# A Mamba-2 and mixture-of-experts layer: the convolution of the preceding tokens, redistributed between the engines

## The chip, the cores and the metric

One Trainium2 chip, all 8 cores, each running the same program on its own 512 tokens without talking to the others. The metric is the device time of the slowest core in microseconds; the median of 3 runs of the kernel before is 371.92 us.

## What is computed

From `reference`, with x of shape (4, 1024, 256):

```python
xn = _layernorm(x)
x = x + _L0_attn_ref(xn, ...) + _L0_ffn_ref(xn, ...)

# _L0_attn_ref: a Mamba-2 mixer, H=32 heads of 64, G=8 groups, state 32, K=4 taps
zxbcdt = (xn @ W_in + b_in) * mup_vector          # z | xBC | dt
xBC = silu(causal_depthwise_conv(xBC, conv_w) + conv_b)
dt = softplus(dt + dt_bias);  a = exp(dt * -exp(A_log))
states = scan of  s_t = a_t * s_(t-1) + dt_t * x_t * B_t
y = states . C + D_param * x;  y = y * silu(z);  group RMS norm;  y @ W_out + b_out

# _L0_ffn_ref: shared expert (704 wide) + 8 experts (176 wide), top 2 of 8
```

## The kernel before

Each of four sequences of 1024 tokens lies on two cores. A core computes its own 512 tokens, and of the 512 preceding ones only what the state at its start needs (`carries` is zero on a core that starts a sequence). The 20 channel blocks of xBC, 128 channels by 512 tokens each, are called CONV blocks; of the preceding tokens 18 of them are needed (`NPREV`; the two blocks of C are left out, only their last 3 columns are kept).

Weights come in as fp32 and are split in the kernel into fp16 high and low halves, `split_high` on ScalarE (L982) and `split_low` on GpSimd (L1222) or VectorE (L1394, two pieces of w_x, the first of w_gu and all of w_z). Every projection is then three fp16 products.

All engines walk one list written out by hand, `MAIN` (L103 to L115). For each entry every engine does its own part, in this order and with no reordering: `("feed", p)` projects blocks 2p and 2p+1 of the preceding tokens into PSUM (TensorE, L581) and evacuates them (ScalarE, L1011 called from L1052). `("prev", p)` convolves that pair on VectorE (L1509), applies SiLU to the pair before it on ScalarE (L1028) and transposes and uses the pairs before those (L654, L661, L1037). `("split", ...)` prepares a piece of weights, `("experts", n)` is one 128-wide block of the experts' inner width: gate and up products on TensorE, SiLU on ScalarE (L1098), products on VectorE (L1601, L1607), a high part on ScalarE (L1080) and a low part on GpSimd (L1261). `("own", p)` is projection, evacuation and convolution of blocks 2p and 2p+1 of the own tokens. `("dt", i)` are the step sizes (softplus as a series) of the preceding (0) and the own (1) tokens, 16 small chained VectorE operations at 128 columns each (L1470). `("tail decay", 0)`, `("take tail", 0)` and `("weigh b", 0)` make the decayed B of the preceding tokens (L1118, L1547, L1553), for which experts_down waits in block 0 (L746).

PSUM: `a_bank`, three banks in turn, hold what ScalarE evacuates (projections, gates, transposed blocks); TensorE waits in `a_slot` for the item three before. `d_bank`, two or three banks, hold what VectorE takes.

The convolution of a block has 4 taps. `u` is a ring of `RU` = 4 input buffers of 515 columns, `acc` a ring of 4 accumulators. For the preceding tokens ScalarE writes `u` (L1016); VectorE copies the last 3 columns of `u` to `hist` (L1514), makes the last tap with the bias as a tensor_scalar (L1499) and the other three as scalar_tensor_tensor (L1501), blocks of a pair in turn; ScalarE's SiLU goes from `acc` into `xs`, another ring of 4 (L1035). For the own tokens the last tap is already made by ScalarE from PSUM (L1018), and GpSimd puts the 3 columns from `hist` ahead of each `u` (`pad`, L1248). ScalarE evacuates block n only when the convolution of block n-4 is done (s_pconv, L1057).

Of the kernel before, what the change touches and what calls it, by code (L numbers as in the profile page):

```python
# [62 lines left out]
RU = 4  # L63
LOW_X_ON_DVE = 2
# [31 lines left out]
def place(k):  # L96
# [14 lines left out]
    ("split", (WGU, 3)), ("experts", 7), ("prev", 8), ("dt", 1), ("experts", 8), ("prev", 9), ("own", 0), ("state", 0),  # L111
# [88 lines left out]
def layer_program(nc, x, w_x, w_z, w_small, w_gu, w_out, w_down, par, rows, constf, constb, c_rows, out):  # L200
    ctx = ExitStack()
    with ctx:
# [113 lines left out]
        acc = [carve(TT) for _ in range(3)] + [early(TT)]  # L316
# [16 lines left out]
        xs = [early(TT) for _ in range(2 * LAG)]  # L333
# [110 lines left out]
        s_da = Signal(sem("s_da"), ["prev", "own"])  # L444
# [107 lines left out]
        def _(pe):  # L552
# [82 lines left out]
            def prev_tail():  # L635

                pe.wait_ge(s_da.sem, s_da.at("prev"))
# [64 lines left out]
            def decay_sums():  # L702

                pe.wait_ge(s_da.sem, s_da.at("own"))
# [272 lines left out]
        def _(act):  # L977
# [33 lines left out]
            def conv_input(item, k, n, tap=False):  # L1011
# [4 lines left out]
                ins = fn(u[n % RU][:, TAPS - 1:UW], b[:, :], ACT.Identity, bias=ev_bias[:, j:j + 1], scale=ev_scale[:, j:j + 1])  # L1016
                if tap:
                    ins = fn(acc[n % RU], b[:, :], ACT.Identity, bias=tap_bias[:, k:k + 1], scale=tap_scale[:, k:k + 1])  # L1018
# [50 lines left out]
            def conv_silu(n):  # L1069
# [3 lines left out]
                fn(xbc[:, CONV_ORDER[n], :], acc[n % RU], ACT.Silu).then_inc(s_silu.sem, 1)  # L1073
# [132 lines left out]
        def _(pool):  # L1206
# [40 lines left out]

            def pad(n):  # L1248
# [26 lines left out]
            for what, p in MAIN:  # L1275
# [74 lines left out]
        def _(dve):  # L1350
# [119 lines left out]
            def steps_dt(i):  # L1470
# [390 lines left out]
```

## Time and profile before

| | |
|---|---|
| median of 3 runs | 371.92 us (371.02 to 372.02) |
| the profiled execution | 374.32 us |
| its span, slowest core (core 1) | 372.5 us (cores: 365.7 to 372.5) |
| granted TensorE clock, core 1 | 0.941 |
| busy: TensorE | 321.5 us, 86% |
| busy: VectorE | 272.6 us, 73% |
| busy: ScalarE | 200.2 us, 54% |
| busy: GpSimd | 124.6 us, 33% |

The span runs from the first to the last instruction of the program on the slowest core; the time of the execution is 1.8 us longer. Busy shares are means over stages with different limits. In rows of the trace, times are microseconds from the start of the span, PE is TensorE, DVE VectorE, ACT ScalarE, POOL GpSimd. An instruction that is held back after it has started is shown longer, not later.

### The profile page before, as it was taken

The page shows a single profiled execution, that of the slowest core. Times are in us where ns is not written, and L with a number is a line of the kernel's source. Part 1 is how long each engine was busy: PE and PEld are TensorE (multiplying, and loading weights), DVE is VectorE, ACT ScalarE, POOL GpSimd, SP SyncE. Part 2 cuts the span into 40 slices and gives each one's busy share as a digit, 9 for nine tenths or more (in the row PEclk, how much of TensorE's full clock was granted, in tenths as well). Part 3 has the DMA queues.
Part 4 walks back from the last instruction along what each step waited for, and adds up shares of the span by engine and source line. Part 5 has one row for each costly group of instructions (what it writes and reads, how often), then busy time and mean ns, then how long its engine had stood idle before and what let it go on. Part 6 is the DMA issues. An engine that isn't in the chain of part 4 may idle for free.

```text
span 372.5 us, 6608 instructions; the slowest of 8 cores (365.7 to 372.5 us)
## 1 busy us (share of the span) xinstructions
PE 321.5 (86%) x2565; PEld 209.0 (56%) x2565; DVE 272.6 (73%) x527; ACT 200.2 (54%) x363; POOL 124.6 (33%) x99
## 2 busy tenths in 40 slices
PE   0647959858499996999999799998999999997996
PEld 0517624424165653643444356886878877576985
DVE  2287389889788959979999945769899635983343
ACT  1292191383947793768785644445665567861000
POOL 1155304133532143084335233432445220445200
PEclk9966998998789999899999989998999999998999
DMA  7991520000000000001000055107110010000001
GB/s 191 327 332 71 166 75 0 0 1 2 0 3 0 2 2 1 2 1 57 2 0 0 0 139 202 31 3 255 30 30 15 19 29 0 2 0 0 2 0 56
DMA packets 7934, 19.05 MB, mean 51 GB/s; under 512 B 992, under 2 KB 5600, under 8 KB 7008
## 3 DMA queue, kind: packets, MB, share of 16 engines
q1 hardware_dynamic: 7904, 18.65, 15.8%
q8 instruction: 20, 0.33, 0.4%
q14 instruction: 10, 0.08, 0.1%
HBM read 17.59 MB, written 1.05 MB: 50 GB/s over the span
## 4 chain that ended last, share of the span: by engine, by line
PE 51%; DVE 21%; ACT 4%; issue 4%; POOL 2%; DVEq 0%; ACTq 0%; POOLq 0%
PE bank L958 7%; DVE arena L1501 6%; PE bank L570 6%; PE bank L572 6%; PE bank L571 6%; PE bank L826 5%; PE bank L820 4%; DVE xbc L1713 3%; PE bank L671 3%; PE bank L774 2%; PE bank L782 2%; PE bank L792 2%; DVE late L1501 2%; PE bank L783 2%; DVE hist L1514 1%
## 5 line engine op out<-in xcount | busy, mean ns | idle before, releaser
L1501 DVE SCALAR_TENSOR_TENSOR arena<-arena,parm 128x512 f32<-128x512 f32 x87 | 67.0, 816 | 3.1 <-ACT arena L1018 2.5
L1148 ACT ACTIVATE arena<-bank,da 128x128 f32<-128x128 f32 x128 | 36.5, 371 | 31.9 <-PE bank L783 25.1
L1016 ACT ACTIVATE arena<-bank,ev_bias,ev_scale 128x512 f32<-128x512 f32 x29 | 22.4, 780 | 31.7 <-PE bank L572 18.0
L1704 DVE SCALAR_TENSOR_TENSOR xbc<-xbc,parm,bank 128x128 f32<-128x128 f32 x64 | 19.3, 344 | 20.4 <-PE bank L826 20.1
L958 PE MATMUL bank<-gu_l,xbc 128*128 128x256 f32 x128 | 31.1, 405 | 0.0
L1261 POOL TENSOR_TENSOR arena<-arena 128x512 f16<-128x512 f32 (+1 forms) x9 | 15.3, 1696 | 39.7 <-ACT arena L1080 39.7
L1737 DVE SCALAR_TENSOR_TENSOR wd_l<-bank,gv,wd_l 128x256 f32<-128x256 f32 x32 | 13.9, 479 | 19.9 <-PE bank L958 17.8
L958 PEld LDWEIGHTS bank<-gu_l,xbc 128*128 128x128 f32 x128 | 25.8, 204 | 4.0
L570 PE MATMUL bank<-xh,gu_h 128*128 128x512 f16 (+1 forms) x68 | 26.4, 389 | 1.6 <-DVE arena L1601 1.2
L571 PE MATMUL bank<-xl,gu_h 128*128 128x512 f16 (+1 forms) x68 | 26.4, 388 | 0.0
L572 PE MATMUL bank<-xh,gu_l 128*128 128x512 f16 (+1 forms) x68 | 26.4, 388 | 0.0
L820 PE MATMUL bank<-arena 128*128 128x128 f32 x128 | 21.4, 291 | 1.8 <-DVE arena L1612 1.8
L570 PE MATMUL bank<-late,wx_h 128*128 128x512 f16 (+1 forms) x40 | 16.0, 406 | 7.7 <-DVE wx_l L1397 4.9
L1601 DVE SCALAR_TENSOR_TENSOR arena<-bank,in_scale,arena 128x512 f32<-128x512 f32 (+1 forms) x17 | 12.6, 744 | 13.1 <-issue 5.6
L1693 DVE TENSOR_TENSOR arena<-arena,bank 128x512 f32<-128x512 f32 x32 | 21.7, 681 | 0.6 <-PE bank L774 0.6
L1309 POOL TENSOR_TENSOR arena<-arena 128x512 f32<-128x512 f32 x8 | 11.1, 1386 | 31.6 <-ACT arena L1136 31.6
L826 PE MATMUL bank<-arena 128*64 128x128 f32 x256 | 21.5, 290 | 0.0
L1501 DVE SCALAR_TENSOR_TENSOR late<-late,parm 128x512 f32<-128x512 f32 x27 | 20.0, 741 | 0.0
L820 PEld LDWEIGHTS bank<-arena 128*128 128x128 f32 x128 | 17.9, 196 | 3.7 <-DVE arena L1612 2.2
L1270 POOL TENSOR_TENSOR arena<-sc,cf 128x1024 f32<-128x1024 f32 x8 | 15.2, 1902 | 13.9 <-PE bank L826 13.9
L620 PE MATMUL bank<-xbc 128*128 128x128 bf16 (+1 forms) x110 | 10.5, 256 | 10.6 <-DMA xbc<-w_x 10.5
L1261 POOL TENSOR_TENSOR late<-arena,late 128x512 f16<-128x512 f32 x8 | 12.1, 1522 | 21.8 <-ACT late L1080 21.8
(253 smaller groups left out, 824.3 us busy)
## 6 DMA issues: line engine op xcount, KB each, us to landing
xbc<-w_x SPq DMA_DIRECT2D x4, 640.0 KB, 10.6
xbc<-w_down SPq DMA_DIRECT2D x1, 2176.0 KB, 10.5
arena<-c_rows SPq DMA_DIRECT2D x32, 64.0 KB, 2.1
gu_h<-w_z SPq DMA_DIRECT2D x1, 2048.0 KB, 9.1
gu_l<-w_out SPq DMA_DIRECT2D x1, 2048.0 KB, 8.9
xbc<-w_gu SPq DMA_DIRECT2D x1, 1152.0 KB, 22.1
arena<-x SPq DMA_DIRECT2D x2, 512.0 KB, 9.0
xbc<-w_gu SPq DMA_DIRECT2D x1, 1024.0 KB, 15.1
```

Of the source, the lines that this page charges most:

```text
L570: mm(o, wh, rh, start=start, stop=False)
L571: mm(o, wh, rl, start=False, stop=False)
L572: return mm(o, wl, rh, start=False, stop=stop)
L820: mm(b[:, span(pr)], sbd[:, g, pr * P:(pr + 1) * P], crep[:, g, :], start=pr == 0, stop=False, skip_group_check=True)
L826: last = mm(b[HP * e:HP * (e + 1), span(pr)], xd[:, (4 * g + h) * HP:(4 * g + h + 1) * HP], mb[s % 2][:, span(h)], start=False, stop=True, ...
L958: last = mm(b[:, j * D:(j + 1) * D], xbc[:, n, span(2 * k + j)], wo[:, n, :], start=n == 2 * g, stop=n == 2 * g + 1)
L1016: ins = fn(u[n % RU][:, TAPS - 1:UW], b[:, :], ACT.Identity, bias=ev_bias[:, j:j + 1], scale=ev_scale[:, j:j + 1])
L1148: ins = fn(lb[s % 2][:, span(h)], b[:, span(h)], ACT.Exp, bias=da_own[:, q, 4 * g + h:4 * g + h + 1])
L1261: gp.tensor_tensor(hl[f % DOWN_LAG][0:m, :], hin[f % 2][0:m, :], hh[f % DOWN_LAG][0:m, :], ALU.subtract).then_inc(s_hl.sem, 1)
L1501: ins = v.scalar_tensor_tensor(a, uu[:, j:j + TT], w, a, ALU.mult, ALU.add)
L1693: v.tensor_tensor(mb[s % 2].rearrange("p (h i) -> p h i", h=4), lb[s % 2].rearrange("p (h i) -> p h i", h=4), acc_bank[g // 4][:, span(k)] ...
L1704: ins = v.scalar_tensor_tensor(xx, xx, d_par[:, 2 * g + k:2 * g + k + 1], b[:, span(k)], ALU.mult, ALU.add)
```

## The change

For the preceding tokens the last tap and the bias are made by ScalarE straight from PSUM, as for the own ones; the last 3 columns are copied by GpSimd, at `("prev", p)` in its order; `xs` goes, SiLU is written in place, and `acc` is one ring of 8 for the preceding and the own blocks. The step sizes of preceding and own tokens are made in one pass of 256 columns, at the place of the first one. Cut to its core (the index arguments of the own blocks change from `n % RU` to `(NPREV + n) % RACC` or `% RU` throughout, and `s_da` becomes a plain semaphore):

```diff
+RACC = 8
 MAIN:
-    ("split", (WGU, 3)), ("experts", 7), ("prev", 8), ("dt", 1), ("experts", 8), ("prev", 9), ("own", 0), ("state", 0),
+    ("split", (WGU, 3)), ("experts", 7), ("prev", 8), ("experts", 8), ("prev", 9), ("own", 0), ("state", 0),
-        acc = [carve(TT) for _ in range(3)] + [early(TT)]
+        acc = [carve(TT) for _ in range(3)] + [early(TT) for _ in range(RACC - 3)]
-        xs = [early(TT) for _ in range(2 * LAG)]
 TensorE, prev_turn:
-                    last = nc.tensor.transpose(b[:, span(q)], xs[j % (2 * LAG)][:, span(q)], ident)
+                    last = nc.tensor.transpose(b[:, span(q)], acc[j % RACC][:, span(q)], ident)
 ScalarE, conv_input:
-                if tap:
-                    ins = fn(acc[n % RU], b[:, :], ACT.Identity, bias=tap_bias[:, k:k + 1], scale=tap_scale[:, k:k + 1])
+                ins = fn(acc[n % RACC], b[:, :], ACT.Identity, bias=tap_bias[:, k:k + 1], scale=tap_scale[:, k:k + 1])
 ScalarE, prev_silu:
-                fn(xs[i % (2 * LAG)], acc[i % RU], ACT.Silu).then_inc(s_psilu, 1)
+                fn(acc[i % RACC], acc[i % RACC], ACT.Silu).then_inc(s_psilu, 1)
+            def turned(j):
+                if j >= NB:
+                    act.wait_ge(a_full.sem, a_full.at(("pxt", j)))
+                elif j >= 0:
+                    act.wait_ge(s_pbt, j + 1)
 ScalarE, prev_feed:
+                    if n == 0:
+                        act.wait_ge(s_tap, 1)
                     if n >= RU:
                         act.wait_ge(s_pconv, n - RU + 1)
+                        act.wait_ge(s_hist, n - RU + 1)
+                    turned(n - RACC)
 ScalarE, own_step:
-                    if n >= RU:
-                        act.wait_ge(s_silu.sem, s_silu.at(n - RU))
                     if n == 0:
-                        act.wait_ge(s_tap, 1)
-                        act.wait_ge(s_psilu, NPREV)
+                        act.wait_ge(s_hist, NPREV)
+                    if n < RU:
+                        act.wait_ge(s_pconv, NPREV - RU + n + 1)
+                    else:
+                        act.wait_ge(s_conv.sem, s_conv.at(n - RU))
+                    if n < RACC:
+                        turned(NPREV + n - RACC)
+                    else:
+                        act.wait_ge(s_silu.sem, s_silu.at(n - RACC))
 GpSimd, at ("prev", p):
+            def keep_ends(p):
+                for n in pair(p, NPREV):
+                    pool.wait_ge(a_done.sem, a_done.at(("pu", n)))
+                    gp.tensor_copy(hist[:, PREV_ORDER[n], :], u[n % RU][:, TT:UW]).then_inc(s_hist, 1)
 VectorE:
-                chunks = slice(i * Q, (i + 1) * Q)
-                e, series, rat, vv, a = ex[:, chunks, 0:H], exi[:, chunks, 0:H], ratio[:, chunks], v_dt[:, chunks], da[:, chunks]
+                e, series, rat, vv, a = ex[:, :, 0:H], exi[:, :, 0:H], ratio, v_dt, da[:, :, :]
 conv_taps:
-                for j in [TAPS - 1] * first + list(range(TAPS - 1)):
+                for j in range(TAPS - 1):
-                        if j == TAPS - 1:
-                            ins = v.tensor_scalar(a, uu[:, j:j + TT], w, conv_b[:, k:k + 1], ALU.mult, ALU.add)
-                        else:
-                            ins = v.scalar_tensor_tensor(a, uu[:, j:j + TT], w, a, ALU.mult, ALU.add)
+                        ins = v.scalar_tensor_tensor(a, uu[:, j:j + TT], w, a, ALU.mult, ALU.add)
 prev_conv:
-                    if n >= RU:
-                        dve.wait_ge(s_psilu, n - RU + 1)
-                    v.tensor_copy(hist[:, PREV_ORDER[n], :], u[n % RU][:, TT:UW])
```

## Rows read from the trace of the kernel before

**Rows 1.** Stretches of core 1: us, busy us (count) by engine, PEclk the granted clock

```profile
100.00:144.80 44.80, 44.80 (x379) 25.53 (x377) 36.29 (x56) 30.29 (x45) 16.40 (x9) 0.95 0.01 1
148.90:152.30 3.40, 3.40 (x38) 2.88 (x37) 3.09 (x11) 1.91 (x3) 0.00 (x0) 0.50 0.00 0
```

**Rows 2.** Waits from 99 us on: who waited for whom, us, times, longest

```profile
PE bank L570 <- DVE arena L1553: 5.3, 1, 5.3
...
PE bank L792 <- ACT xbc L1073: 2.5, 1, 2.5
```

**Rows 3.** ScalarE's timeline, 45 to 67 us: start, us, instruction, [idle before, released by]

```profile
49.73 0.78 ACT L1016 ACTIVATE arena<-bank,ev_bias,ev_scale 128x512 f32<-128x512 f32 x1 [0.35 <-PE bank L572]
...
64.84 0.78 ACT L1016 ACTIVATE arena<-bank,ev_bias,ev_scale 128x512 f32<-128x512 f32 x1 [7.45 <-DVE arena L1501]
...
66.18 0.69 ACT L1098 ACTIVATE arena<-bank,down_s 128x512 f32<-128x512 f32 x1
```

**Rows 4.** VectorE's timeline, 53 to 76 us

```profile
54.13 0.75 DVE L1601 SCALAR_TENSOR_TENSOR arena<-bank,in_scale,arena 128x512 f32<-128x512 f32 x1
...
56.54 3.97 DVE L1514 COPY hist<-arena 128x3 f32<-128x3 f32 x1
...
68.83 0.27 DVE L1514 COPY hist<-arena 128x3 f32<-128x3 f32 x2
...
69.92 4.06 DVE L1501 SCALAR_TENSOR_TENSOR arena<-arena,parm 128x512 f32<-128x512 f32 x6
```

**Rows 5.** GpSimd's timeline, 56 to 68 and 82 to 88 us

```profile
56.42 4.06 POOL L1225 TENSOR_TENSOR gu_l<-wd_h,gu_h 128x2048 f16<-128x2048 f32 x1 [11.67 <-ACT gu_h L989]
...
82.07 4.10 POOL L1225 TENSOR_TENSOR gu_l<-wd_l,gu_h 128x2048 f16<-128x2048 f32 x1 [4.02 <-ACT gu_h L989]
86.13 1.15 POOL L1261 TENSOR_TENSOR late<-arena,late 128x512 f16<-128x512 f32 x1
```

**Rows 6.** VectorE's timeline, 76 to 101 us

```profile
76.33 0.95 DVE L1475 RECIPROCAL late<-late 128x128 f32<-128x128 f32 x1
...
83.61 2.58 DVE L1514 COPY hist<-arena 128x3 f32<-128x3 f32 x1
```

**Rows 7.** VectorE's groups over the span: count, busy us, mean ns, idle before

```profile
L1514 DVE COPY hist<-arena 128x3 f32<-128x3 f32 x14 | 10.6, 786 | 0.0
...
L1480 DVE SCALAR_TENSOR_TENSOR late<-late 128x128 f32<-128x128 f32 x12 | 3.5, 292 | 0.4
...
L1447 DVE TENSOR_TENSOR late<-late,row 128x256 f32<-128x256 f32 x1 | 0.4, 426 | 0.0
```

**Rows 8.** ScalarE's timeline, 75 to 101 us

```profile
91.37 0.78 ACT L1016 ACTIVATE arena<-bank,ev_bias,ev_scale 128x512 f32<-128x512 f32 x1 [6.28 <-DVE arena L1501]
```

**Rows 9.** Timelines of VectorE and GpSimd around 120 us

```profile
120.42 4.07 DVE L1501 SCALAR_TENSOR_TENSOR arena<-arena,parm 128x512 f32<-128x512 f32 x3
...
120.14 2.48 POOL L1225 TENSOR_TENSOR wd_l<-xbc,wd_h 128x1088 f16<-128x1088 f32 x1 [1.07 <-ACT wd_h L989]
```

**Rows 10.** GpSimd's timeline, 159 to 182 us

```profile
159.61 3.44 POOL L1261 TENSOR_TENSOR arena<-arena 128x512 f16<-128x512 f32 x1 [12.40 <-ACT arena L1080]
...
167.02 0.64 POOL L1255 TENSOR_TENSOR arena<-hist,parm 128x3 f32<-128x3 f32 x1
```

**Rows 11.** Timelines of GpSimd, ScalarE, VectorE and TensorE, 125 to 149 us

```profile
135.23 4.58 POOL L1225 TENSOR_TENSOR gu_l<-xbc,gu_h 128x2304 f16<-128x2304 f32 x1 [12.62 <-ACT gu_h L989]
...
126.67 0.78 ACT L1016 ACTIVATE arena<-bank,ev_bias,ev_scale 128x512 f32<-128x512 f32 x1 [0.64 <-PE bank L572]
...
135.06 0.67 ACT L1098 ACTIVATE arena<-bank,down_s 128x512 f32<-128x512 f32 x1
...
142.43 4.05 DVE L1501 SCALAR_TENSOR_TENSOR arena<-arena,parm 128x512 f32<-128x512 f32 x6
...
136.70 0.38 PE L570 MATMUL bank<-xh,gu_h 128*128 128x512 f16 x1
...
147.69 0.39 PE L570 MATMUL bank<-xh,wx_h 128*128 128x512 f16 x1 [2.87 <-ACT out_t L1041]
```

More of the change, by code:

```diff
@@ L443, in layer_program @@
         s_route = sem("s_route")
-        s_da = Signal(sem("s_da"), ["prev", "own"])
+        s_da = sem("s_da")
+        s_hist = sem("s_hist")
         s_parts = {"cmb": sem("s_parts_cmb"), "cum": sem("s_parts_cum")}
@@ L635, in prev_tail @@
             def prev_tail():
-                pe.wait_ge(s_da.sem, s_da.at("prev"))
+                pe.wait_ge(s_da, 1)
                 b = d_slot("ptail")
@@ L702, in decay_sums @@
             def decay_sums():
-                pe.wait_ge(s_da.sem, s_da.at("own"))
+                pe.wait_ge(s_da, 1)
                 b = d_slot("sums")
@@ L1009, in exponentials, with conv_input @@
                 fn(ex, exi, ACT.Exp).then_inc(s_ex, 1)
-            def conv_input(item, k, n, tap=False):
+            def conv_input(item, k, n):
                 act.wait_ge(a_full.sem, a_full.at(item))
@@ L1072, in conv_silu @@
                 act.wait_ge(s_conv.sem, s_conv.at(n))
-                fn(xbc[:, CONV_ORDER[n], :], acc[n % RU], ACT.Silu).then_inc(s_silu.sem, 1)
+                fn(xbc[:, CONV_ORDER[n], :], acc[(NPREV + n) % RACC], ACT.Silu).then_inc(s_silu.sem, 1)
             def inner_high(f):
@@ L1251, in pad @@
                     pool.wait_ge(s_conv.sem, s_conv.at(n - RU))
-                elif n == 0:
-                    pool.wait_ge(s_pconv, NPREV)
+                else:
+                    pool.wait_ge(s_pconv, NPREV - RU + n + 1)
+                if n == 0:
+                    pool.wait_ge(s_hist, NPREV)
                     pool.wait_ge(a_done.sem, a_done.at("pc"))
-                gp.tensor_tensor(u[n % RU][:, 0:TAPS - 1], hist[:, CONV_ORDER[n], :],
+                gp.tensor_tensor(u[(NPREV + n) % RU][:, 0:TAPS - 1], hist[:, CONV_ORDER[n], :],
                                  carries.broadcast_to([P, TAPS - 1]), ALU.mult).then_inc(s_u.sem, 1)
@@ L1282, in _ @@
                     split_low(*p, s_lo[p[0]])
+                if what == "prev":
+                    keep_ends(p)
                 if what == "three banks":
@@ L1482, in steps_dt, with conv_taps @@
                 link(v.tensor_scalar(vv, vv, 0.0, None, ALU.max))
-                link(v.scalar_tensor_tensor(dt[:, chunks], series, 2.0, vv, ALU.mult, ALU.add))
-                link(v.tensor_tensor(a, dt[:, chunks], neg_a[:, :].unsqueeze(1).broadcast_to([P, Q, H]), ALU.mult))
-                v.tensor_scalar(a, a, DECAY_FLOOR, None, ALU.max).then_inc(s_da.sem, 1)
-            def conv_taps(blocks, done, first=True):
+                link(v.scalar_tensor_tensor(dt[:, :, :], series, 2.0, vv, ALU.mult, ALU.add))
+                link(v.tensor_tensor(a, dt[:, :, :], neg_a[:, :].unsqueeze(1).broadcast_to([P, Q2, H]), ALU.mult))
+                v.tensor_scalar(a, a, DECAY_FLOOR, None, ALU.max).then_inc(s_da, 1)
+            def conv_taps(blocks, done):
                 last = {}
-                for j in [TAPS - 1] * first + list(range(TAPS - 1)):
+                for j in range(TAPS - 1):
                     for k, n in blocks:
-                        uu, a = u[n % RU], acc[n % RU]
+                        uu, a = u[n % RU], acc[n % RACC]
                         w = conv_w[:, TAPS * k + j:TAPS * k + j + 1]
@@ L1590, in own_conv @@
                 if pair(p, NCONV):
-                    conv_taps([(CONV_ORDER[n], n) for n in pair(p, NCONV)], s_conv.sem, first=False)
+                    conv_taps([(CONV_ORDER[n], NPREV + n) for n in pair(p, NCONV)], s_conv.sem)
             def inner(n):
@@ L1642, in _ @@
                 if what == "dt":
-                    if p == 0:
-                        dve.wait_ge(s_neg_a, 1)
-                        link(v.tensor_scalar(neg_a[:, :], neg_a[:, :], -1.0, None, ALU.mult))
-                    steps_dt(p)
+                    dve.wait_ge(s_neg_a, 1)
+                    link(v.tensor_scalar(neg_a[:, :], neg_a[:, :], -1.0, None, ALU.mult))
+                    steps_dt()
                 if what == "take tail":
```

11 lines of the change are left out of this document (3 added, 8 removed).

## The prediction

> **What bounds the kernel now.** I read the page's busy shares first (the table above: TensorE leads, VectorE is next), then stretches, then TensorE's waits, then the timelines of the stretches that the edit touches. The shares hide that this is two programs. From 100.0 to 144.8 us TensorE is busy for all of 44.80 us, at a granted clock of 0.95 [rows 1], and also for nearly all that follows, with waits of 2.87 us at 147.69 [rows 11] and 2.5 us at L792 [rows 2]. Before 100 us it waits for the others again and again; its largest wait is the 5.3 us for L1553 [rows 2], which end near 100. So an edit to the convolution of the preceding tokens changes the time in three ways only: it moves the moment near 100 us at which TensorE is released (call the shift D1), it moves the release at 147.7 (D2), or it makes TensorE wait where it now does not.
>
> **What is removed, in sum.** VectorE loses 18 copies to `hist` (14 of them 10.6 us, mean 786 ns) [rows 7], 18 first taps, and the second pass of the step sizes. That mean is not the cost of the work. A copy of 3 columns took 3.97 us at 56.54 [rows 4], another 2.58 us at 83.61 [rows 6], both ending with a GpSimd subtraction (56.42 + 4.06; 82.07 + 4.10) [rows 5]: VectorE was held. The question is whether the taps that move up into those places are held too. They are: three L1501 took 4.07 us at 120.42 instead of 2.07, beside a GpSimd L1225 from 120.14 to 122.62 [rows 9]; and GpSimd's L1261 took 3.44 us at 159.61 [rows 10], while taps ran, where it took 1.15 at 86.13 [rows 5]. What the edit really frees per pair is two short copies, 0.2 us, and two first taps, 0.9 us: where nothing holds them, they stand between 68.83 and 69.92 [rows 4], 1.1 us. Nine pairs make 10 us of VectorE time; the rest of the rows' sum is holding, which the next instruction inherits.
>
> **What is added.** ScalarE does 18 taps more. From one evacuation at 64.84 through the next to the SiLU at 66.18 is 1.34 us [rows 3], so an activation of this shape occupies 0.67 us: 12 us in all, 1.34 per pair. (The Trainium skill, VectorE: DVE Perf Modes, section The TRN2 errata, gives a PSUM source 172 cycles plus one per column at 1.2 GHz, 0.57 us here; by it each pair would cost 1.14 us and my sum would fall by some 0.4 us. The row decides.) GpSimd does 18 copies of 3 columns; its pads of that size take 0.64 us behind a running tap [rows 10]. Two waits come with them. GpSimd waits for a block's evacuation before its copies, with tokens_low, the splits and inner_low queued behind; the order by hand has each `feed` ahead of its `prev`, so the evacuation is done before GpSimd gets there, and I cost it at nothing (were it late, the next split would be late by as much). ScalarE waits for the copy of block n-4 before it evacuates block n, with the gates and SiLUs queued behind it; the copies stand behind GpSimd's splits, and this one matters below. The ring of 8 also waits for the transposes of block n-8, which end two pairs before; it costs nothing.
>
> **The step sizes.** The first pass runs around 76 to 82 us, ahead of L1601 on VectorE. With 256 columns instead of 128, eleven one-speed operations grow by 0.133 us each (0.426 against 0.292) [rows 7], 1.5 us; four tensor_scalar by some 0.07, 0.3 us; the reciprocal, 0.95 us [rows 6], by something between 0.13 (as the others) and 0.95 (doubled). It is three times as long as its neighbours at the same width, so mostly per column: I take 0.8. Sum 2.5 us (1.9 to 2.8), all of it before L1601. The second pass, as long as the first, goes from its place behind the taps of blocks 16 and 17. I cost its removal at nothing: TensorE covers it, since from 148 on it waits for no VectorE operation until L792 [rows 2], and that wait is set by the own blocks' last taps, which are unchanged. If the cover were gone it would be worth up to 5.5 us.
>
> **D1, step by step** (shift of the same event against before):
> - Blocks 2 to 5 give ScalarE four taps more, 2.7 us, less the 0.35 us that it waited at 49.73 [rows 3]: gate 0 and the split behind it +2.3. Gate 0, its table load and SiLU 2.0 us behind the last evacuation (49.73 + 0.78), ends at 54.8 instead of 52.5, so L1601, at 54.13 today [rows 4], starts +0.7.
> - VectorE is ready for the taps of blocks 2 and 3 at 57.3 (today the copy starts at 56.54). GpSimd's 4.06 us subtraction is ready at 58.7. They exclude each other: 4.0 + 4.1 us from 57.3 end at 65.4 in either order. If GpSimd gets in between two taps, block 6 can be evacuated at 64.8; if it waits for the whole chain, the two copies behind it come last, and it is 65.6. Today 64.84 [rows 3]: -0.1 to +0.8. So the 4 us of holding are not won.
> - Two taps on ScalarE before gate 1: +1.3. Makes +1.2 to +2.1.
> - Copies and first taps gone before 69.92 [rows 4]: -1.1. Makes +0.1 to +1.0.
> - Step sizes: +2.5. L1601 of block 2 stands at +2.6 to +3.5.
> - The next GpSimd subtraction (82.07) is moved by ScalarE, +0.1 to +1.0 and two taps 1.35: 83.5 to 84.4, until 87.6 to 88.5. VectorE is ready at 86.2 to 87.1 and is held less long than today. Its six taps take 4.0 us, and 1.1 more if the L1261 queued on GpSimd gets in.
> - Block 10 is evacuated after the fifth tap, 3.4 us from the first, and after the copies behind the subtraction: 91.8 (taps first, copies at their end) to 93.1. Today 91.37 [rows 8]: +0.4 to +1.7. Two taps more, 1.3 us, stand between it and the exponential that feeds L1547 and L1553. **D1 = +1.7 to +3.1, I take +2.4.**
>
> **100 to 144.8.** TensorE is the bound; ScalarE's taps fall partly into its own waits there (0.64 us at 126.67, the like before most evacuations), and gate 7, at 135.06 today, comes about 0.75 later. TensorE takes the bank that gate 7 frees at 136.70; it would be free at 136.5 [rows 11]. Cover of 0.2 us, so nothing; if it is gone, each further us on ScalarE is one of TensorE.
>
> **D2.** TensorE stands still from 144.8 to 147.69, 1.2 us after the taps of blocks 16 and 17 end (142.43 + 4.05) [rows 11]. New: GpSimd's 4.58 us subtraction (135.23) starts 0.75 later and ends at 140.6; VectorE waits for it, then runs 4.0 us of taps. If the two L1261 behind it stay out, they end at 144.6; if both get in (1.0 us each), at 146.7. TensorE restarts at 145.8 to 147.9: D2 = -1.9 to +0.2. Near end: the pads, the nearest rows for work queued behind a GpSimd operation while a tap waits, got in after one tap [rows 10]. I take -0.3.
> The Trainium skill (SBUF — State Buffer, sections SBUF: two separate sides and Who interferes with whom) has the pair of ports as a lock held for one whole instruction; by it the L1261 would always get in after one tap, and the sum would be at the upper ends, +3.3. The trace has both: 3.44 us is longer than one tap, 0.64 us is not [rows 10].
>
> **Sum.** 2.4 - 0.3 = +2.1 us. The profiled execution took 374.32 us (span 372.5); it would take 376.4. The median of the runs is 371.92, 2.4 below it; so 374.0.
>
> **Rivals.**
> 1. No change that can be measured (a measurement of this kernel tells 0.3%, 1.1 us): D1 at its low end, 1.7, and D2 at -1.9 to -0.9. -0.2 to +0.8, about 372.3. For: both hang on GpSimd staying outside a chain of taps, as at 159.61. Chance 0.25.
> 2. Faster. The place is the wait at 147.7. If the taps of 16 and 17 end before 143.6, the whole 2.9 us go, and with them perhaps the half clock behind it: from 148.9 to 152.3 the granted clock was 0.50, the 1.2 GHz level, after TensorE's pause [rows 1]; that cost 1.7 us. 1.7 - 2.9 - 1.7 = -2.9: 369.0. Against it: the subtraction of 4.58 us ends at 140.6 and 4.0 us of taps follow; it needs ScalarE's delay to vanish too. Chance 0.16.
> 3. VectorE's taps are not held by GpSimd. Then blocks 6 and 10 come 1.7 and 3.2 us earlier and the 147.7 wait goes: about -5, 367. The held taps at 120.42 speak against it [rows 9]. Chance 0.04.
> 4. Much slower: copies late for the ring. The copies of blocks 12 and 13 stand behind the subtraction of 120.14 [rows 9]. If they also wait for the chain of taps of 14 and 15, they come at 129.8, where block 16 is evacuated at 126.67 today [rows 11]. 3.1 us on ScalarE, past the cover of 0.2 us: +2.1 + 2.9, 376.9. The pad at 167.02 is against it [rows 10]. Chance 0.12.
> The forecast has 0.43. Faster 0.20, same 0.25, slower 0.55.
>
> **Range.** The forecast's own is 372.9 to 375.3. It must take in rival 1, part of 2 and the edge of 4; TensorE's pauses move, and one stretch of half clock more or less is 1.7 us either way. 369.8 to 377.0.
>
> **What would show each step.** L1501 of blocks 2, 3 and 6, 7 with one instance of 2 to 4 us; ScalarE's evacuation of block 6 at 64.8 to 65.6, of block 10 at 91.8 to 93.1; sixteen step-size operations of 8.6 us before L1601; the wait for L1553 ending at 101.5 to 102.9; the wait before own block 1 between 1.0 and 3.1 us; VectorE about 15 us less busy (10 of the pairs, 3 of the passes, and what it is held less), ScalarE 12 more. Wrong, if block 6 is evacuated before 64, if TensorE waits anywhere from 103 to 145, or if its waits after 150 change.

## The result, and the profile after

The kernel after took 375.31 us (median of 4 runs, 374.53 to 376.13), the kernel before, beside it, 371.97 (4 runs, 371.02 to 372.37): ratio 1.0094, 95% interval 1.0064 to 1.0124, +3.3 us. Forecast were +2.1 us and 374.0. In some executions the cores of one die run at a lower granted clock than the others; those are left out of every time below (f2 had no other), and of the profiled executions of e3, f2 and k1, which are such ones, only shifts up to 150 us are read.

The page of the kernel after: busy us of each engine, its share of the span, instructions.

```profile
span 372.7 us, 6587 instructions; the slowest of 8 cores (367.3 to 372.7 us)
...
PE 322.1 (86%) x2565; PEld 208.1 (56%) x2565; DVE 260.6 (70%) x475; ACT 211.7 (57%) x381; POOL 135.5 (36%) x117
```

VectorE is 12 us less busy, ScalarE 11.5 and GpSimd 11 more. An engine at 70% has lost work, and the kernel is slower: the shares say nothing of the path. Core 5, the slowest, first, since core 1, on which the rows of before were read, turned out differently in one place. ScalarE, VectorE and GpSimd up to gate 1 (in rows of after L1017 is the evacuation, L1018 ScalarE's tap, L1517 a tap on VectorE, L1614 and L1620 are L1601 and L1607 of before, L1236 is the subtraction, L1262 the copy, L1279 the low part L1261 of before):

```profile
63.70 0.78 ACT L1017 ACTIVATE arena<-bank,ev_bias,ev_scale 128x512 f32<-128x512 f32 x1 [4.91 <-DVE arena L1517]
64.38 0.77 ACT L1018 ACTIVATE late<-bank,late 128x512 f32<-128x512 f32 x1
65.04 0.78 ACT L1017 ACTIVATE late<-bank,ev_bias,ev_scale 128x512 f32<-128x512 f32 x1
65.70 0.79 ACT L1018 ACTIVATE late<-bank,late 128x512 f32<-128x512 f32 x1
66.37 0.70 ACT L1109 ACTIVATE arena<-bank,down_s 128x512 f32<-128x512 f32 x1
...
58.42 4.58 DVE L1517 SCALAR_TENSOR_TENSOR late<-late,parm 128x512 f32<-128x512 f32 x1
...
57.83 4.62 POOL L1236 TENSOR_TENSOR gu_l<-wd_h,gu_h 128x2048 f16<-128x2048 f32 x1 [14.29 <-ACT gu_h L990]
62.40 0.65 POOL L1262 COPY hist<-arena 128x3 f32<-128x3 f32 x1
62.99 0.72 POOL L1262 COPY hist<-late 128x3 f32<-128x3 f32 x1
```

The hold that a 3-column copy had carried [rows 4] is now in a tap, 4.58 us for 0.75 us of work, and ends 0.55 us behind the subtraction (57.83 + 4.62), where the copy ended with it. Both copies get in behind it, one tap each. Block 6 is evacuated about when it was [rows 3], and two taps of ScalarE later comes gate 1. Then the step sizes. On core 5:

```profile
82.55 0.42 DVE L1503 TENSOR_TENSOR da<-dt,neg_a 128x256 f32<-128x256 f32 x1
83.01 0.29 DVE L1504 TENSOR_SCALAR da<-da 128x256 f32<-128x256 f32 x1
83.22 0.74 DVE L1614 SCALAR_TENSOR_TENSOR arena<-bank,in_scale,arena 128x512 f32<-128x512 f32 x1
84.07 0.69 DVE L1620 TENSOR_TENSOR arena<-arena,bank 128x512 f32<-128x512 f32 x1
84.67 3.42 DVE L1517 SCALAR_TENSOR_TENSOR late<-arena,parm,late 128x512 f32<-128x512 f32 x1
...
83.48 4.07 POOL L1236 TENSOR_TENSOR gu_l<-wd_l,gu_h 128x2048 f16<-128x2048 f32 x1 [6.32 <-ACT gu_h L990]
```

And on core 1:

```profile
83.34 4.30 DVE L1503 TENSOR_TENSOR da<-dt,neg_a 128x256 f32<-128x256 f32 x1
87.68 0.29 DVE L1504 TENSOR_SCALAR da<-da 128x256 f32<-128x256 f32 x1
87.89 0.74 DVE L1614 SCALAR_TENSOR_TENSOR arena<-bank,in_scale,arena 128x512 f32<-128x512 f32 x1
88.73 0.69 DVE L1620 TENSOR_TENSOR arena<-arena,bank 128x512 f32<-128x512 f32 x1
89.34 0.75 DVE L1517 SCALAR_TENSOR_TENSOR late<-arena,parm,late 128x512 f32<-128x512 f32 x1
...
83.30 4.06 POOL L1236 TENSOR_TENSOR gu_l<-wd_l,gu_h 128x2048 f16<-128x2048 f32 x1 [5.35 <-ACT gu_h L990]
```

This is the main reading. On core 5 the pass is over 0.2 us before the subtraction starts; L1614 and L1620, whose one operand is a PSUM bank, then run beside the subtraction at their usual 0.74 and 0.69 us, and only the tap behind them waits. On core 1 the pass had two instructions to go. L1503 reads two SBUF tensors, is held 4.30 us, and L1614 and L1620 run afterwards, beside nothing. Six of the eight cores went as core 1, cores 3 and 5 the other way. In the trace of before the same two operations had run beside the subtraction of 82.07 [rows 5]:

```profile
82.16 0.74 DVE L1601 SCALAR_TENSOR_TENSOR arena<-bank,in_scale,arena 128x512 f32<-128x512 f32 x1
83.01 0.69 DVE L1607 TENSOR_TENSOR arena<-arena,bank 128x512 f32<-128x512 f32 x1
```

TensorE on core 1, then on core 5 (idle before, and what ended it):

```profile
88.69 0.60 PE L725 MATMUL bank<-cmbb,cb 27*128 27x512 bf16 x1 [6.48 <-DVE arena L1614]
103.40 0.38 PE L571 MATMUL bank<-arena,wd_h 128*128 128x512 f16 x1 [3.96 <-DVE arena L1566]
```

```profile
101.42 0.58 PE L571 MATMUL bank<-arena,wd_h 128*128 128x512 f16 x1 [6.61 <-DVE arena L1566]
...
127.10 0.39 PE L571 MATMUL bank<-late,wx_h 128*128 128x512 f16 x1 [0.57 <-ACT out_t L1043]
149.27 0.39 PE L571 MATMUL bank<-xh,wx_h 128*128 128x512 f16 x1 [2.45 <-ACT out_t L1043]
```

Below, **release** is the shift against before of that restart near 100 us. The cores do not reach the changed part at the same moment, so it is counted from the start of ScalarE's first high half of w_gu (45.36 us in the trace of before, 45.37 in that of after, core 1), core by core, and averaged over the eight. The restart of before on core 1, behind the wait of 5.3 us [rows 2]:

```profile
99.78 0.58 PE L570 MATMUL bank<-arena,wd_h 128*128 128x512 f16 x1 [5.27 <-DVE arena L1553]
```

So core 1 has 103.40 - 99.78 = +3.6. The eight of the profiled execution: +3.6, +3.6, +3.9, +2.4, +3.6, +2.9, +3.6, +3.6, mean **+3.4**. From there to own block 1 (147.69 before) the mean moves by -0.1 to +3.3: a new pause of 0.57 us at 127, and a wait of 2.45 instead of 2.87 [rows 11].

Last, the cores do not end in the order in which they pass 150 us. The two that escaped the hold, cores 3 and 5, ended last, at 372.6 and 372.7 us; the six held ones ended at 367.3 to 371.7. Windows of core 4 and of core 5: length, busy us (count) of PE, PEld, DVE, ACT, POOL, granted clock, DMA share, GB/s.

```profile
150.00:216.00 66.00, 62.66 (x350) 29.20 (x351) 58.53 (x86) 48.62 (x79) 25.37 (x25) 1.00 0.03 10
250.00:260.00 10.00, 8.19 (x155) 6.82 (x153) 9.90 (x17) 6.10 (x15) 4.44 (x3) 1.00 0.82 238
```

```profile
150.00:216.00 66.00, 63.48 (x345) 29.78 (x344) 57.58 (x84) 47.21 (x76) 25.33 (x25) 0.97 0.03 10
250.00:260.00 10.00, 8.19 (x85) 6.43 (x83) 9.02 (x20) 5.85 (x15) 2.43 (x2) 0.83 0.58 147
```

Core 4 restarts at 150.8 us, 1.5 later than core 5, and ends 4.2 sooner (368.5 against 372.7): core 5 is at half clock (the 1.2 GHz level) for a part of both windows, core 4 in neither. In the second window that is worth 1.7 us (0.17 of 10 us). So the shift at 150 us and the time of the slowest core can differ by a few such stretches, on top of what the change does.

### The profile page after: what moved, and what is told of

The parts are those of the page before. It is cut to its first block, busy times and chain, and to the rows that moved or that the text cites. A ratio compares the mean times of both kernels' runs of the same rounds, so it can differ in the third digit from the quotient of the medians.

```text
span 372.7 us, 6587 instructions; the slowest of 8 cores (367.3 to 372.7 us)
## 1 busy us (share of the span) xinstructions
PE 322.1 (86%) x2565; PEld 208.1 (56%) x2565; DVE 260.6 (70%) x475; ACT 211.7 (57%) x381; POOL 135.5 (36%) x117
## 4 chain that ended last, share of the span: by engine, by line
PE 50%; DVE 20%; issue 5%; ACT 4%; POOL 2%; DVEq 0%; ACTq 0%; POOLq 0%
PE bank L959 7%; DVE late L1517 7%; PE bank L571 6%; PE bank L573 6%; PE bank L572 6%; PE bank L827 5%; PE bank L821 4%; DVE arena L1517 3%; DVE xbc L1725 3%; PE bank L775 2%; PE bank L672 2%; PE bank L783 2%; PE bank L793 2%; PE bank L784 2%; DVE arena L1614 1%
## 5 line engine op out<-in xcount | busy, mean ns | idle before, releaser
L1517 DVE SCALAR_TENSOR_TENSOR arena<-arena,parm 128x512 f32<-128x512 f32 x45 | 37.4, 874 | 3.8 <-ACT late L1018 3.8
L1017 ACT ACTIVATE arena<-bank,ev_bias,ev_scale 128x512 f32<-128x512 f32 x29 | 22.6, 780 | 28.2 <-PE bank L573 18.2
L1517 DVE SCALAR_TENSOR_TENSOR late<-arena,parm,late 128x512 f32<-128x512 f32 x42 | 35.6, 898 | 2.8 <-ACT late L1018 2.8
L959 PE MATMUL bank<-gu_l,xbc 128*128 128x256 f32 x128 | 30.2, 397 | 0.0
L571 PE MATMUL bank<-xh,gu_h 128*128 128x512 f16 (+1 forms) x68 | 27.6, 406 | 0.7 <-ACT arena L1018 0.6
L572 PE MATMUL bank<-xl,gu_h 128*128 128x512 f16 (+1 forms) x68 | 27.5, 405 | 0.0
L573 PE MATMUL bank<-xh,gu_l 128*128 128x512 f16 (+1 forms) x68 | 27.3, 401 | 0.0
L1279 POOL TENSOR_TENSOR arena<-arena 128x512 f16<-128x512 f32 (+1 forms) x9 | 14.0, 1553 | 35.4 <-ACT arena L1086 35.4
L1614 DVE SCALAR_TENSOR_TENSOR arena<-bank,in_scale,arena 128x512 f32<-128x512 f32 (+1 forms) x17 | 12.6, 743 | 20.3 <-issue 8.6
L1517 DVE SCALAR_TENSOR_TENSOR late<-late,parm 128x512 f32<-128x512 f32 x27 | 26.5, 983 | 0.0
L1279 POOL TENSOR_TENSOR late<-arena,late 128x512 f16<-128x512 f32 x8 | 13.9, 1737 | 22.2 <-ACT late L1086 22.2
```

The lines of the kernel that those rows point to most:

```text
L571: mm(o, wh, rh, start=start, stop=False)
L572: mm(o, wh, rl, start=False, stop=False)
L573: return mm(o, wl, rh, start=False, stop=stop)
L959: last = mm(b[:, j * D:(j + 1) * D], xbc[:, n, span(2 * k + j)], wo[:, n, :], start=n == 2 * g, stop=n == 2 * g + 1)
L1279: gp.tensor_tensor(hl[f % DOWN_LAG][0:m, :], hin[f % 2][0:m, :], hh[f % DOWN_LAG][0:m, :], ALU.subtract).then_inc(s_hl.sem, 1)
L1517: ins = v.scalar_tensor_tensor(a, uu[:, j:j + TT], w, a, ALU.mult, ALU.add)
```

## Experiments

Kernels measured together share their runs of before: 372.1 us for e1 to e4, 372.4 for f1, f2, g1 and after again, 371.9 for h1 to h3, 372.2 for k1 (medians). "Pass" is how the step sizes are made, "taps on ScalarE" which blocks' last taps ScalarE makes, "block 10" the shift of its evacuation. Shifts are in us against before, means over the eight cores of the profiled execution.

| kernel | pass | copies | taps on ScalarE | block 10 | release | us (executions) |
|---|---|---|---|---|---|---|
| after | one | GpSimd | all | +2.1 | +3.4 | 375.3 (4) |
| after again | one | GpSimd | all | +2.4 | +3.8 | 375.8 (4) |
| e1 | two | GpSimd | all | +0.2 | +1.6 | 373.4 (3) |
| e2 | one | GpSimd | none | +2.8 | +2.8 | 372.7 (2) |
| e3, h3 | one | VectorE | all | +2.2, +2.3 | +3.6, +3.7 | 377.0 (1), 377.3 (3) |
| e4 | one | VectorE | none | +3.3 | +3.3 | 375.5 (3) |
| f1 | two | GpSimd | none | -0.6 | -0.6 | 370.7 (7) |
| g1 | two | GpSimd | 2 to 5 | -1.5 | -1.5 | 370.6 (4) |
| h1 | two | GpSimd | 6, 7, 10, 11 | -0.1 | +1.3 | 375.2 (1) |
| h2 | two | GpSimd | 2 to 5, 12 to 17 | -1.3 | -1.3 | 370.6 (6) |
| f2 | one, split early | GpSimd | all | +1.9 | +3.2 | no time |
| k1 | one, subtraction behind it | GpSimd | all | +1.2 | +2.5 | 374.9 (4) |

**The first four: one part undone, one part alone.** e1 is after with the step sizes in two passes (the edits are cut to their core here and below; widths and waits follow):

```diff
-    ("split", (WGU, 3)), ("experts", 7), ("prev", 8), ("experts", 8),
+    ("split", (WGU, 3)), ("experts", 7), ("prev", 8), ("dt", 1), ("experts", 8),
-                e, series, rat, vv, a = ex[:, :, 0:H], exi[:, :, 0:H], ratio, v_dt, da[:, :, :]
+                chunks = slice(i * Q, (i + 1) * Q)
+                e, series, rat, vv, a = ex[:, chunks, 0:H], exi[:, chunks, 0:H], ratio[:, chunks], v_dt[:, chunks], da[:, chunks]
```

> The changed kernel with the step sizes again in two passes of 128 columns (dt 0 ahead of experts 2, dt 1 ahead of experts 8). Theory (the loss is the longer pass ahead of L1601 of block 2, 2.5 us, and the collision of its end with GpSimd's subtraction, some 1.3 us more on most cores): the release near 100 us comes 2.5 to 3.8 us earlier, time 371.9 +-1, that is the kernel before. The second pass costs nothing back. Rival (the loss is ScalarE's 18 taps, 12 us of it): 374.5 to 375.5, as changed. Rival (VectorE's relief behind block 17 was worth something): above 373.

Measured: release +1.6 instead of +3.4; the pass is 1.8 to 2.2 us of it. That is less than the 2.5 to 3.8 us expected, and the time, 373.4, lies above the expected 370.9 to 372.9. It lies where the rival of VectorE's relief had it, but not for its reason: the wait before own block 1 is 2.45 us, as in after. The second pass behind the taps of 16 and 17 costs nothing there, and taking it away gains nothing. The +1.6 that is left over before is that of ScalarE's taps less what f1 gains (below).

e2 is after with the last taps as a tensor_scalar on VectorE again:

```diff
-                ins = fn(acc[n % RACC], b[:, :], ACT.Identity, bias=tap_bias[:, k:k + 1], scale=tap_scale[:, k:k + 1])
+                if not on_dve(n):
+                    ins = fn(acc[n % RACC], b[:, :], ACT.Identity, bias=tap_bias[:, k:k + 1], scale=tap_scale[:, k:k + 1])
```

> The changed kernel with the last taps of the preceding blocks back on VectorE (tensor_scalar), the ring of 8, GpSimd's copies and the one pass kept. Theory: ScalarE's path to block 10 loses two pairs of taps, 2.7 us, VectorE's gets back 0.9 us twice or less where GpSimd held it anyway: 1 to 2 us faster than changed, 373.3 to 374.3. Rival (ScalarE's taps are the loss): 372 or less. Rival (VectorE's first taps are what counts): slower than changed, 376 or more.

Measured: block 10 later than in after (+2.8 against +2.1), the release earlier (+2.8 against +3.4), since ScalarE's two taps between them (1.3 us) are gone; no pause at 127. The time, 372.7, is below the expected 373.3 to 374.3 and lower than the release explains.

e3 is after with the copies on VectorE, at their old place:

```diff
-                if what == "prev":
-                    keep_ends(p)
+                    v.tensor_copy(hist[:, PREV_ORDER[n], :], u[n % RU][:, TT:UW]).then_inc(s_hist, 1)
```

> The changed kernel with the copies of the last columns back on VectorE, all else kept. Theory: a copy costs 0.1 us where it is free, and where GpSimd holds VectorE it takes over a hold that the tap behind it has now; ScalarE no longer waits for copies queued behind a subtraction. Within 0.7 us of the changed kernel, 374.6 to 376. Rival (the copies behind the splits are the new wait): 1 us or more faster, 374.3 or less.

Measured: 377.0 us in a single execution, above the expected 374.6 to 376; h3 below is the same kernel. e4 is before with the one pass and nothing else:

```diff
-                chunks = slice(i * Q, (i + 1) * Q)
+                chunks = slice(0, Q2)
```

> The kernel before with only the step sizes made in one pass of 256 columns at the place of the first. Theory: the pass alone moves L1601 of block 2 by 2.5 us and the release near 100 us by 2.5 to 3.6; nothing comes back behind block 17: 374.5 to 375.6. Rival (ScalarE's taps are the loss): within 1 us of before, 371 to 373. Rival (the relief is worth its 5.5 us): faster than before.

Measured: 375.5 us; the one pass alone costs as much as the whole change. VectorE, GpSimd and TensorE of its core 1:

```profile
81.82 4.21 DVE L1481 SCALAR_TENSOR_TENSOR late<-late 128x256 f32<-128x256 f32 x1
...
87.52 0.74 DVE L1601 SCALAR_TENSOR_TENSOR arena<-bank,in_scale,arena 128x512 f32<-128x512 f32 x1
...
81.69 4.06 POOL L1225 TENSOR_TENSOR gu_l<-wd_l,gu_h 128x2048 f16<-128x2048 f32 x1 [4.02 <-ACT gu_h L989]
...
149.99 0.39 PE L570 MATMUL bank<-xh,wx_h 128*128 128x512 f16 x1 [2.87 <-ACT out_t L1041]
```

The subtraction takes the lock inside the pass, on all eight cores here, and on all eight of e2 (4.21 us). The wait before own block 1 is 2.87 us, the number of before [rows 11], without a second pass.

**The copies alone, and taps by their place.** f1 is e2 with the step sizes in two passes as in e1.

> The kernel after with the last taps of the preceding blocks back on VectorE and the step sizes in two passes: what stays is the copies to hist on GpSimd and the ring of 8. From the four earlier runs (shift of TensorE's release near 100 us against before, core 1): one pass alone +3.3, with the copies on GpSimd +2.8, with the taps on ScalarE too +3.6, without the one pass +1.7. Theory (until 100 us VectorE's and GpSimd's work that excludes each other is one queue; each removed piece of it is won, each added one paid): -0.5, from the nine pairs of copies; slowest core within 0.3% of before, 371 to 372.5. Rival (the copies stand behind GpSimd's subtraction and are late for the ring): 0 to +2, and a pause of TensorE between 103 and 145 us.

Measured: release -0.6, 370.7 us, ratio 0.9963 (0.9947 to 0.9979): **faster than before**. The time is just below the expected 371 to 372.5. What f1 keeps is the copies on GpSimd and the ring of 8 together; no run has one without the other, so the gain is not divided between them.

g1 and h1 differ from f1 only in the condition that puts a tap on ScalarE:

```diff
-            return n < NPREV and (True)
+            return n < NPREV and (not 2 <= n <= 5)          # g1
+            return n < NPREV and (n not in (6, 7, 10, 11))  # h1
```

> As the copies-only kernel (step sizes in two passes, copies on GpSimd, ring of 8), with ScalarE making the last taps of blocks 2 to 5 alone, those that it makes while VectorE is still busy with the routing. Theory (a tap on ScalarE is free where VectorE's queue is the later of the two, and costs 0.67 us where ScalarE's chain of evacuation, gate and exponential is): gate 0 +2.3 but L1601/L1614 of block 0 only +0.7 as in the run after; block 6 at -0.3, gate 1 at -0.3 (it was +1.0 with the taps of 6 and 7 on ScalarE), L1614 of block 2 at -1.3, release near 100 at -1 to -1.5 against before; no pause of TensorE at 127. Slowest core 369.5 to 371.5. Rival (ScalarE's taps cost by their number, wherever they stand): 4 of 18 taps, +0.2, as the copies-only kernel or a little slower.

> The counterpart of the kernel with ScalarE's taps at blocks 2 to 5: the copies-only kernel (two passes, copies on GpSimd, ring of 8) with ScalarE making the last taps of blocks 6, 7, 10 and 11 alone, those that stand on its chains to gate 1 and to the exponential. Theory (where a tap stands decides): gate 1 at +1.1 against before, block 10 evacuated at about 0, TensorE's release near 100 at +1.4 to +1.8 (it was -0.5 without these taps, -1.2 to -1.7 with taps at 2 to 5), slowest core 372.5 to 374.5. Rival (ScalarE's taps cost by their number): release at -0.5 to -1.5, as for the four taps at 2 to 5, slowest core 370.5 to 371.5.

Measured: the same number of taps moved, release -1.5 and +1.3. ScalarE of g1, with block 6 and gate 1, and TensorE's restarts of g1, then of h1, core 1:

```profile
63.25 0.78 ACT L1020 ACTIVATE arena<-bank,ev_bias,ev_scale 128x512 f32<-128x512 f32 x1 [4.92 <-DVE arena L1532]
63.93 0.77 ACT L1020 ACTIVATE late<-bank,ev_bias,ev_scale 128x512 f32<-128x512 f32 x1
64.59 0.68 ACT L1113 ACTIVATE arena<-bank,down_s 128x512 f32<-128x512 f32 x1
...
97.29 0.58 PE L574 MATMUL bank<-arena,wd_h 128*128 128x512 f16 x1 [5.27 <-DVE arena L1581]
144.80 0.39 PE L574 MATMUL bank<-xh,wx_h 128*128 128x512 f16 x1 [2.65 <-ACT out_t L1047]
```

```profile
101.02 0.59 PE L574 MATMUL bank<-arena,wd_h 128*128 128x512 f16 x1 [6.60 <-DVE arena L1581]
```

The rival by number falls. h1's +1.3 is a little under the +1.4 to +1.8 that was expected; its one time, 375.2, is too little to weigh, and above the expected 372.5 to 374.5. g1: ratio 0.9959 (0.9943 to 0.9975), which the slowest core does not tell apart from f1; the mean over all cores of these executions does, 366.6 against 367.4 us (before 369.1, after again 371.4). f1 and g1 beat both kernels of this case.

h2 adds the taps of 12 to 17 to g1.

> As the kernel with ScalarE's taps at blocks 2 to 5, with those of blocks 12 to 17 on ScalarE as well, in the stretch in which TensorE is busy throughout. Theory (there ScalarE has about 0.2 us to spare): release near 100 unchanged at -1.2 to -1.6 against before; a pause of TensorE of about 0.6 us near 125 that the kernel without these taps has not, and the wait near 147 some 0.2 us shorter; 0.3 us or so longer than that kernel, 370.7 to 371.7. Rival (six first taps less on VectorE shorten the wait near 147 by more than the pause costs): that wait at 2 us or less, 369.5 to 370.5.

```profile
123.35 0.39 PE L574 MATMUL bank<-late,wx_h 128*128 128x512 f16 x1 [0.56 <-ACT out_t L1047]
145.51 0.39 PE L574 MATMUL bank<-xh,wx_h 128*128 128x512 f16 x1 [2.44 <-ACT out_t L1047]
```

The pause is there, 0.56 us, and the wait is 0.2 shorter, as expected; the times cannot tell the difference (370.6, ratio 0.9958, 0.9918 to 0.9999).

h3 is e3 again.

> The kernel after with the copies to hist back on VectorE, measured again, since only one undisturbed execution of it (377.0 us) is at hand. Theory: release near 100 at +4.0 against before where the kernel after has +3.6, slowest core 376 to 377.5, about 1 us above the kernel after. Rival (the copies cost no more than 0.2 us a pair wherever they stand): within 0.5 us of the kernel after, 375 to 376.

Measured: 377.05, 377.25 and 377.33 us. On the six cores whose pass is held the release is +4.0 to +4.2 where after has +3.6 to +3.9; so the copies on GpSimd are worth 0.3 to 0.4 us there. In time the two kernels are 1.5 to 2 us apart; the release does not explain the rest.

**Where the subtraction stands.** f2 moves the split of the third piece one place up.

```diff
-    ("prev", 2), ("spread", WDOWN), ("scale", WDOWN), ("dt", 0), ("experts", 2), ("feed", 4), ("split", (WGU, 2)), ("prev", 3),
+    ("prev", 2), ("split", (WGU, 2)), ("spread", WDOWN), ("scale", WDOWN), ("dt", 0), ("experts", 2), ("feed", 4), ("prev", 3),
```

> The kernel after, with the third piece of w_gu split one step earlier: right behind the convolution of blocks 4 and 5, so that GpSimd's 4.1 us subtraction runs at about 73 to 77.4 us instead of 83.4 to 87.5, away from the end of the step sizes and from the taps of blocks 6 and 7. Theory (one queue of work that excludes each other; VectorE has next to nothing to wait for between 67 and 99 us): the 4.1 us only change their place. The scale of w_down on GpSimd comes about 3 us later, L1614 of block 2 at about 87, block 10 evacuated at 91 to 91.5; that is the place that cores 3 and 5 have in the run after (91.7), and 2.2 us ahead of the other six (93.7), whose long pass was held by the subtraction. Release near 100 at -0.3 to -2.3 against after, slowest core 373 to 375. Rival (the subtraction beside the taps is itself the cost): block 10 at 89 to 89.5, release 4 us earlier, slowest core 371 or less.

```profile
77.74 0.15 DVE L1409 TENSOR_SCALAR up_s<-gmax 128x1 uint32<-128x1 uint32 x1 [4.08 <-POOL gmax L1231]
```

GpSimd subtracts from 72.72 to 77.20, the scale of w_down waits in its queue, and VectorE waits 4.08 us for that: the 4.1 us only changed their place. The release is +3.2, 0.2 us earlier than in after and 0.5 earlier than in after again, so barely at the near end of the expected -0.3 to -2.3, and block 10 (92.61 on core 1) comes later than the expected 91 to 91.5. The rival's 4 us did not come. r1 is the kernel after, unchanged.

> The kernel after, unchanged, on the chip of this batch. Theory: six cores of eight held in the one pass (L1614 of block 2 near 87.9), two not (83.2), or another split of the eight, since 0.1 us decides; slowest core 374.5 to 376.2, and the mean over cores about 2 us above the kernel before. Rival (the collision is a property of single cores of one chip): the same two cores escape it.

Measured: 375.8 us, ratio 1.0090 (1.0058 to 1.0122), and this time all eight cores held; neither case is a property of a core. k1 adds one wait to after:

```diff
                 if what == "split":
+                    if p == (WGU, 2):
+                        pool.wait_ge(s_da, 1)
                     split_low(*p, s_lo[p[0]])
```

> The kernel after with one wait more: GpSimd starts the subtraction of the third piece of w_gu only when the one pass of the step sizes is done, so that it never takes the lock inside the pass and runs beside L1614 and L1620, which read PSUM. Nothing else is changed; the subtraction starts 0.1 to 0.7 us later than it is ready. Theory (on the six to eight cores held in the pass, the 1.4 us that L1614 and L1620 ran beside the subtraction are what is lost): no core with a step-size operation above 0.5 us, L1614 of block 2 at about +2 against before on all cores (it was +5.7 on the held ones), block 10 evacuated at +1.1 to +1.5 (+2.3), release near 100 at +2.4 to +2.9 (+3.6 to +3.9), slowest core 0.7 to 1.5 us below the kernel after, 374 to 375. Rival (the order is indifferent, each waits for the other in either case): release within 0.3 us of the kernel after, slowest core 375.5 to 376.2.

VectorE and GpSimd, core 3:

```profile
81.88 0.74 DVE L1616 SCALAR_TENSOR_TENSOR arena<-bank,in_scale,arena 128x512 f32<-128x512 f32 x1
82.73 0.69 DVE L1622 TENSOR_TENSOR arena<-arena,bank 128x512 f32<-128x512 f32 x1
83.33 3.33 DVE L1519 SCALAR_TENSOR_TENSOR late<-arena,parm,late 128x512 f32<-128x512 f32 x1
...
82.05 4.07 POOL L1236 TENSOR_TENSOR gu_l<-wd_l,gu_h 128x2048 f16<-128x2048 f32 x1 [6.22 <-DVE da L1506]
```

No core is held inside the pass, block 10 comes at +1.2 instead of +2.1 to +2.4, the release is +2.3 to +2.9 on all eight. One wait more takes away 1.2 us at the release against after again: the collision's price there is shown. The slowest core tells less: 374.9 us, ratio 1.0072 (1.0030 to 1.0115), which overlaps with that of after. The mean over all cores of the same executions is 370.0 (369.0 before), in after again 371.4 (369.1 before).

## Why the prediction was right or wrong, step by step

The direction and the path held: slower through D1, D2 about nothing. The overlap of step 1, the cover of step 7 and the size of two terms were off. The measured 375.3 lies at the upper edge of the forecast's own 372.9 to 375.3.

1. **The subtraction beside the pass: the step that failed.** The prediction had the subtraction start at 83.5 to 84.4 and L1601 of block 2 at +2.6 to +3.5, that is at 84.8 to 85.7. By these numbers the pass is still running when the subtraction starts, and the prediction let it run on, holding only the taps. Eleven of the sixteen operations read two SBUF tensors as the taps do; on six cores (eight in the repeat) one of them was held for 4.3 us. L1614 of block 2 came at +5.7 where it is held, at +1.9 and +2.3 on cores 3 and 5. What that costs is not the 4.3 us, since the taps would have waited anyway, but the 1.4 us that L1601 and L1607 had run beside the subtraction: 1.2 us (k1). The Trainium skill (SBUF — State Buffer, section SBUF: two separate sides) names VectorE operations with two SBUF inputs, against a GpSimd operation that reads SBUF, and makes the one that starts first the holder; L1503 held and L1614 not held on the same chip agree.
2. **Step sizes, +2.5 at L1601.** The unheld pass took 8.0 us on core 5 (75.19 to 83.22), 1.9 more than the 6.1 of before. The reciprocal took 1.75 us where 0.95 + 0.8 was taken, and the growth of the operations is the predicted 2.5; but in the pass of before one operation of 0.29 us had itself been held for 0.6 us, beside an L1261 at 76.89 (1.16 us), and after, the longer reciprocal covers that:

```profile
77.32 0.88 DVE L1476 TENSOR_TENSOR late<-late 128x128 f32<-128x128 f32 x1
```

On its own (e4) the pass costs +3.3 at the release, undone (e1) it gives back 1.8 to 2.2. The difference lies in the subtraction, which ScalarE's taps make 1.2 us later in e1 than in before: L1614 of block 2 stands at -0.1 and block 10 at +0.2. Behind a long pass that lateness would be hidden; this is argued, no run has it alone. So the parts do not add up: -0.6 (f1), +2.2 for the taps (e1 against f1), +3.3 (e4) are 4.9, and together they are 3.4 to 3.8. The sum had treated this rightly, by following one chain instead of adding parts.

3. **ScalarE's taps.** L1601 of block 0 +0.7: measured +0.7 on seven cores, +1.1 on one. Block 6 at -0.1 to +0.8: measured -0.3, beyond the near end. Gate 1 at +1.2 to +2.1: +1.1. In h1 the taps of 6 and 7 make gate 1 1.3 us later than in f1, but block 10 only 0.5 (VectorE's queue has two taps less there, which can explain it); those of 10 and 11 cost their full 1.3 behind it. The taps of 2 to 5, beside VectorE's late queue, gain 0.8 (g1).
4. **Copies, 0.2 us a pair.** f1: -0.6 at the release, with three pairs ahead of it (the ring of 8 in the same figure).
5. **The taps are held (rival 3 wrong).** L1517 took 4.58 and 3.42 us. VectorE 15 us less busy: it was 12.
6. **D1 = +1.7 to +3.1.** Block 10 at +0.4 to +1.7 held on cores 3 and 5 (+1.1, +1.5), whose release was +2.4 and +2.9; the mean of all is +3.4, outside, by step 1.
7. **100 to 144.8, cover 0.2 us, so nothing.** Wrong by its own criterion: TensorE waits 0.57 us at 127.10, for the transposed block behind ScalarE's taps.
8. **D2 = -0.3.** It was -0.1 in the mean, from -0.5 to +0.5 core by core. The wait shrank by 0.4 us, and the pause at 127 took 0.57, which the sum had left out. That the two nearly cancel is luck. Both L1279 behind the subtraction got in, which is the prediction's upper end; GpSimd on core 5:

```profile
137.83 4.57 POOL L1236 TENSOR_TENSOR gu_l<-xbc,gu_h 128x2304 f16<-128x2304 f32 x1 [11.25 <-ACT gu_h L990]
142.35 1.61 POOL L1279 TENSOR_TENSOR late<-arena,late 128x512 f16<-128x512 f32 x1
143.91 1.31 POOL L1262 COPY hist<-arena 128x3 f32<-128x3 f32 x2
145.18 1.67 POOL L1279 TENSOR_TENSOR late<-arena,late 128x512 f16<-128x512 f32 x1
...
173.64 3.15 POOL L1279 TENSOR_TENSOR arena<-arena 128x512 f16<-128x512 f32 x1 [4.43 <-ACT arena L1086]
```

By the rule of a lock for one whole instruction (the Trainium skill, SBUF — State Buffer, section Who interferes with whom) the prediction had its sum at the upper ends, +3.3, and took the middle of D1 and -0.3 for D2 instead. What stood queued behind a subtraction did get in after one tap (0.65 and 0.72 us for the copies, 1.61 and 1.67 us for L1279). Yet at 173.64 an L1279, released by ScalarE onto a running chain, took 3.15 us, more than one tap, so the measurement does not give one tap always. Nor does the rule make up the +3.3 that came: it was step 1's collision, without which (cores 3 and 5) D1 was inside its range.

9. **The second pass at nothing.** Right: e1 and e4 have the waits of after and of before at own block 1, 2.45 and 2.87 us, whether a second pass stands there or not.
10. **Rival 4, copies late for the ring.** Did not happen: copies get in after one tap, as the pads had.

**What stays open.** Releases and times do not move together. f1 gains 0.6 us at the release and 1.7 at the slowest core; e2, released at +2.8, takes 372.7 us where e4, at +3.3, takes 375.5. Each pause is followed by half clock on some cores and not on others, and at TensorE's wait near 215 us (L793) the shifts have already shrunk (e2 from +2.7 to +1.5, after from +3.3 to +2.5). The stretches go with the end: from 250 to 260 us the granted clock was 0.83 or 0.84 on four cores of e4, which ended at 372.4 to 373.7, and 1.00 on the other four, at 367.7 to 370.3; in e2 it was 1.00 on all eight, and none ended above 370.4. What decides which core gets the stretch is not shown.

## What to carry to other kernels

Before merging or moving work on VectorE, write down when GpSimd's long instructions start, and lay the new work against them: what has one of its two operands in PSUM ran beside them here, what reads two SBUF tensors did not, and a queue in which a PSUM reader covers GpSimd's lock loses that cover when the work ahead of it grows. Work moved to a less busy engine gains where the giver's queue is the late one and costs up to its full length where the receiver's is; four taps were worth -0.8 or +1.9 us at the release against f1 by place alone. And take a change apart before judging it: here one of three parts carried a gain (f1: 0.4%), which the other two hid.

## What the runs showed of the hardware

- An operation of VectorE with one of its two operands in PSUM ran at its usual 0.74 us inside GpSimd's 4.07 us subtraction; one with two SBUF inputs, started 0.04 us after the subtraction, took 4.30 us.
- A reciprocal of 128x256 took 1.75 us on VectorE, one of 128x128 0.95 [rows 6]; the operations of the pass with two tensor inputs went from 0.29 to 0.42 or 0.43 us.
- GpSimd's operations that were queued behind a subtraction got the lock in the middle of a chain of VectorE's, one operation later (0.65 and 0.72 us for 3 columns; L1279 1.6 to 1.7 us). One that was released onto a running chain took 3.15 us.
- Whether the pass or the subtraction came first was decided by tenths of a microsecond, core by core, and made 1.2 us at the release.
